# Cross attention of layer 0: TensorE's turn written in another order (scores in four runs, query projection first), and the query copies ahead of the exponentials

## Chip, cores, metric

The kernel runs on one Trainium2 chip, on all 8 cores at once. Every core has its own TensorE (PE in the rows), VectorE (DVE), ScalarE (ACT), GpSimd (POOL) and SyncE (SP). The stages that matter here are computed by each core for all tokens, and nothing in them waits for another core. The metric is the device time of the slowest core, in microseconds.

## The reference

A decoder of two layers over x of shape (32, 64, 512). Each layer is self attention, cross attention and a feed forward, each with a residual and a layer norm behind it. The change lies in the cross attention of layer 0. It takes 512 "time" positions and 64 channels in 8 heads of 8, and each position sees a window of 16 positions of the context:

```python
q = _pointwise(Wq, bq, x)
k = _pointwise(Wk, bk, cond)
v = _pointwise(Wv, bv, cond)
k = jnp.pad(k, ((0, 0), (0, 0), (pad_left, pad_right)))
v = jnp.pad(v, ((0, 0), (0, 0), (pad_left, pad_right)))
idx = jnp.arange(T)[:, None] + jnp.arange(W)[None, :]
k_win = k[:, :, idx].reshape(B, H, hd, T, W)
v_win = v[:, :, idx].reshape(B, H, hd, T, W)
dots = jnp.einsum('bhdt,bhdtw->bhtw', qh, k_win) * scale
attn = jax.nn.softmax(dots, axis=-1)
out = jnp.einsum('bhtw,bhdtw->bhdt', attn, v_win)
out = out.reshape(B, C, T)
return _pointwise(Wo, bo, out)
```

## The kernel before

The 2048 rows of x are 16 tiles (NT = 16) of 128 rows. The function `attentions0` does the self attention of layer 0 and then, in the same block, its cross attention. Each engine has its own program, written out by hand as a loop over turns, and semaphores tie the engines together; there is no scheduler. One turn `t` of the cross attention works on several tiles at once: the scores and softmax of tile t+1, the projections of the query and the key of tile t+2 and of the value of tile t, the turned probabilities of tile t, the weighted sum ("attend") and head selection of tile t-1, and the output projection and residual of tile t-2.

TensorE's work in a turn, by the lines of the profile:

- L887, L892, L896 (`project_q`, `project_k`, `project_v`) and L961 (`cross_output`): one float32 matmul each of 512 columns. A float32 matmul shows as two MATMUL records. These four are called long below.
- L916: a bfloat16 matmul that writes the window mask ("band") into a bank of scores; two per half of the heads.
- L922 (`cross_scores`): 64 float32 matmuls of 32 columns per half (g = 0, 1) of the heads, which is 128 records. Small.
- L952 (`cross_attend`): 64 float32 matmuls of 64 columns per phase (0 and 1), 128 records. Small. Phase 0 of tile t-1 is cut in two halves around the value projection.
- L933 (16 transposes of probabilities) and L904 (8 transposes of values).
- L355 and L358: in every second turn, at its end, transposes of a piece of the feed forward's weights ("block"), which are prepared in this stage on the side.

VectorE's turn is: `cross_softmax_a` for g = 0 (L1283 maximum, L1287 subtraction), the residual L1312 and the layer norm's moments (L137 to L141), `cross_softmax_a` for g = 1, block work (L306 to L317 in one turn, L401, L332 and L334 in the next), `own_heads` of phase 0 (L1306, three instructions), `cross_softmax_b` (L1292, L1297), `ends` (L1317, L1318) and `own_heads` of phase 1. ScalarE copies the projections out of PSUM (L1109 four query copies, one per head of a quarter; L1117 key; L1123 value), does the exponentials (L1136), the copies of turned probabilities (L1144) and values (L1130), and the first head of each phase (L1152).

Waits that the change touches: phase 1 of `cross_attend` waits for `own_heads` of phase 0 (`o_step`), since both use the same PSUM tile. `cross_turn_probs` waits for the subtraction of tile t+1 (`centred`), since the turned probabilities overwrite its scores. The four projections, the turned values and the blocks share two banks of PSUM in the order that `USES` lists; each use waits until the use two places ahead of it has been emptied, by `keep_q` (ACT), `keep_k` (ACT), `keep_v` (ACT) or, for the output projection "y", by the residual on DVE.

## Time and profile before

| | value |
|---|---|
| time, median of 3 runs | 1308.96 us (1307.13 to 1310.77) |
| the profiled execution's own time | 1318.67 us |
| its span on the slowest core (core 0) | 1316.7 us |
| spans of the 8 cores in it | 1292.6 to 1316.7 us |
| mean granted TensorE clock, core 0 | 0.859 |
| mean granted TensorE clock, cores 1 to 7 | 0.864 to 0.893 |
| busy on core 0: PE, DVE, ACT, POOL | 1086.2, 987.0, 658.4, 385.2 us |

The profiled execution's time is 1.97 us over its span, which is what lies around the first and the last instruction. A granted clock of 1.00 stands for TensorE's upper level, 2.4 GHz, and 0.50 for the lower one, 1.2 GHz. The cross attention of layer 0 lies between about 304 us and 625 us of the span.

### The profile page before, as it was taken

The numbers are of one execution on the slowest core, as the hardware profiler recorded it, in microseconds if no ns is written. First come the engines' busy times: TensorE is split into PE (matmuls) and PEld (weight loads), VectorE is DVE, ScalarE is ACT, GpSimd is POOL, SyncE is SP. The second block draws the span as 40 slices with busy tenths as digits, with TensorE's granted clock in tenths as the row PEclk, the third lists the DMA queues.
The fourth block names the chain that finished last, engine by engine and source line by source line (L and its number), as shares of the span: only waits on it lengthen the run. The fifth ranks groups of instructions, "written<-read, shape, count | busy, mean of one in ns | idle before, by whom it ended". The sixth has DMA issues, their size and how long they took to land. (4 is left out here: it accounts for less than half of the span.)

```text
span 1316.7 us, 34332 instructions; the slowest of 8 cores (1292.6 to 1316.7 us)
## 1 busy us (share of the span) xinstructions
PE 1086.2 (82%) x14970; PEld 685.1 (52%) x14970; DVE 987.0 (75%) x1462; ACT 658.4 (50%) x962; POOL 385.2 (29%) x301
## 2 busy tenths in 40 slices
PE   2799999978999999988399999996636998956477
PEld 1466666645666666665244444443333765624464
DVE  2788888875688777776667549998983598879764
ACT  2355555564565555554122239997952455423121
POOL 0355555551333232433100012222650011114410
PEclk9798888998989787888599999997857999977689
DMA  6111111131121111100201012243427557412100
GB/s 148 30 51 45 42 49 49 37 80 57 47 71 60 62 46 58 52 20 19 81 25 41 1 48 101 96 138 123 160 72 206 152 171 232 153 42 52 53 10 17
DMA packets 55425, 98.50 MB, mean 75 GB/s; under 512 B 14476, under 2 KB 17644, under 8 KB 53900
## 3 DMA queue, kind: packets, MB, share of 16 engines
q1 hardware_dynamic: 55276, 96.31, 23.7%
q8 instruction: 118, 1.93, 0.6%
q14 instruction: 31, 0.25, 0.1%
HBM read 75.58 MB, written 20.71 MB: 73 GB/s over the span
## 5 line engine op out<-in xcount | busy, mean ns | idle before, releaser
L1803 PE MATMUL f0g_ps_w<-f0x_xqT,f0u_wgu 128*128 128x512 f16 (+1 forms) x1056 | 232.6, 381 | 5.3 <-ACT f0g_up L1865 4.0
L1803 PEld LDWEIGHTS f0g_ps_w<-f0x_xqT,f0u_wgu 128*128 128x128 f16 (+1 forms) x1056 | 105.6, 101 | 127.6 <-ACT f0g_up L1865 5.9
L1424 POOL TENSOR_TENSOR a_pr<-a_pr,a_cross_rs 128x1024 f32<-128x1024 f32 x32 | 60.5, 1912 | 156.6 <-DVE a_cross_rs L1297 156.6
L2082 POOL TENSOR_SCALAR f_inner<-f0g_gate_count,f0g_gate_par 128x512 f32<-128x512 uint16 (+1 forms) x44 | 33.9, 771 | 213.5 <-ACT f0g_gate_count L1855 213.5
L1136 ACT ACTIVATE a_pr<-a_sc 128x1024 f32<-128x1024 f32 x32 | 33.9, 1059 | 111.0 <-DVE a_sc L1287 110.9
L922 PEld LDWEIGHTS a_ps_s<-a_kp,a_full 32*64 32x64 f32 x4096 | 74.7, 150 | 27.7 <-issue 27.7
L922 PE MATMUL a_ps_s<-a_kp,a_full 32*64 32x32 f32 x4096 | 79.7, 233 | 10.9 <-issue 10.8
L811 PE MATMUL a_ps_qkv<-a_w_all,f0w_wd 128*128 128x512 f16 (+1 forms) x384 | 75.1, 359 | 14.7 <-DVE f0w_wd L57 14.7
L1283 DVE TENSOR_REDUCE a_cross_mx<-a_ps_s 128x32 f32<-128x1024 f32 x32 | 39.1, 1222 | 53.1 <-PE a_ps_s L922 53.1
L1844 ACT ACTIVATE f_inner<-f0g_ps_w 128x512 f32<-128x512 f32 (+1 forms) x44 | 26.3, 598 | 90.5 <-PE f0g_ps_w L1803 90.5
L811 PEld LDWEIGHTS a_ps_qkv<-a_w_all,f0w_wd 128*128 128x128 f16 x384 | 40.4, 106 | 46.7 <-issue 20.0
L1968 DVE TENSOR_REDUCE f0g_gate_ends<-f_inner 128x1 f32<-128x512 f32 (+1 forms) x44 | 30.1, 684 | 45.6 <-ACT f_inner L1844 45.5
L1306 DVE SCALAR_TENSOR_TENSOR a_w_all<-a_ps_r,a_head_mask,a_w_all 128x256 f32<-128x256 f32 x96 | 46.4, 483 | 17.9 <-ACT a_w_all L1152 15.3
L1417 POOL TENSOR_TENSOR a_pr<-a_pr,a_rs 128x2048 f32<-128x2048 f32 x16 | 58.0, 3623 | 3.8 <-DVE a_rs L1271 3.8
L880 PE MATMUL a_ps_r<-a_w_all,f0w_wd 128*128 128x512 f16 x192 | 50.0, 416 | 6.7 <-ACT f0w_wd L1056 6.7
L157 POOL TENSOR_TENSOR a_rstd<-a_ve,keep_m_half 128x1 f32<-128x1 f32 x32 | 17.6, 550 | 115.1 <-DVE a_ve L141 115.1
L1090 ACT ACTIVATE a_pr<-a_sc 128x2048 f32<-128x2048 f32 x16 | 30.7, 1916 | 38.2 <-DVE a_sc L1262 38.2
L2521 PE MATMUL m_ps_w<-m_xT,m_wq 128*128 128x256 f16 x384 | 46.5, 280 | 0.0
L2572 PE MATMUL m_ps_yo<-h_out_weights,m_aT 128*128 128x512 f16 x192 | 44.1, 387 | 2.9 <-DVE m_aT L57 2.9
L1109 ACT ACTIVATE a_full<-a_ps_qkv,a_q_bias,a_head_mask 128x512 f32<-128x512 f32 x64 | 44.5, 774 | 3.5 <-PE a_ps_qkv L887 3.0
L1258 DVE TENSOR_REDUCE a_mx<-a_ps_s 128x32 f32<-128x2048 f32 x16 | 36.7, 2291 | 12.3 <-PE a_ps_s L846 12.2
L1406 POOL TENSOR_TENSOR f0w_wd<-f0w_wd 128x512 f32<-128x512 f32 x16 | 20.3, 1269 | 79.4 <-DVE f0w_wd L1251 79.4
(337 smaller groups left out, 2726.8 us busy)
## 6 DMA issues: line engine op xcount, KB each, us to landing
up_scratch<-f0g_up SPq DMA_DIRECT2D x40, 256.0 KB, 2.5
f0x_xqT<-up_scratch SPq DMA_DIRECT2D x10, 1024.0 KB, 4.8
x_after<-a_xn SPq DMA_DIRECT2D x32, 256.0 KB, 2.2
h_stage<-in_latent_q SPq DMA_DIRECT2D x8, 1024.0 KB, 7.8
h_stage<-in_latent_o SPq DMA_DIRECT2D x8, 1024.0 KB, 8.7
a_xt<-in_x SPq DMA_DIRECT2D x16, 256.0 KB, 3.3
a_xt<-x_after SPq DMA_DIRECT2D x16, 256.0 KB, 2.8
f0u_xg<-x_after SPq DMA_DIRECT2D x16, 256.0 KB, 2.6
```

Source lines behind the costliest of these rows:

```text
L811: mm = pe.matmul(ps_qkv[:, lo:hi], xT[:, m, c, :], w_all[:, n, c, lo:hi], start=(c, m, n) == products[0], stop=(c, m, n) == products[-1])
L880: mm = pe.matmul(bank("y", turn).rearrange("p c n -> p (c n)"), oT[:, m, c, :], w_all[:, n, c, NW:], start=(c, m, n) == products[0], stop= ...
L922: mm = pe.matmul(cross.ps_s[64 * u:64 * u + 64, r, n, :], cross.q[part, turn % 2, 2 * n + u, :, :].rearrange("p h a -> p (h a)"), cross.kp ...
L1109: ins = nc.scalar.activation(cross.q[:, turn % 2, :, h, :], cross.bank("q", turn).rearrange("p (n a) -> p n a", a=cross.W), ACT.Identity, ...
L1258: nc.vector.tensor_reduce(mx[:, :], scores, AX.X, ALU.max).then_inc(mx_ready, 1)
L1283: nc.vector.tensor_reduce(cross.per_row(cross.mx, g), cross.pair(cross.ps_s, g), AX.X, ALU.max).then_inc(cross.mx_ready, 1)
L1306: nc.vector.scalar_tensor_tensor(cross.own(phase), cross.found(h), cross.head_mask[:, h:h + 1], cross.own(phase), ALU.mult, ALU.add).then_ ...
L1417: nc.gpsimd.tensor_tensor(part, part, rs[:, :].unsqueeze(2).broadcast_to([P, NH, S]), ALU.mult).then_inc(probs_ready, 1)
L1424: nc.gpsimd.tensor_tensor(part, part, cross.per_row(cross.rs, g).unsqueeze(2).broadcast_to([P, 2 * cross.SLOTS, cross.SPAN]), ALU.mult).th ...
L1803: mm = pe.matmul(ps_w[0:r, bank, :], wgu[:, a, m, c, it * P:it * P + r], xqT[:, g, b, c, :], start=(c, a, b) == products[0], stop=(c, a, b ...
L2521: mm = pe.matmul(b[:, r * STEP:(r + 1) * STEP], pieces.wq[:, g % 2, m, c, h * HD1:(h + 1) * HD1], xT[:, n, c, :], start=(c, m, n) == produ ...
L2572: mm = pe.matmul(ps_y[:, t, :], aT[:, m, r, 2 * t:2 * t + 2, :].rearrange("p b q -> p (b q)"), pieces.wo[:, g % 2, n, r, :], start=g == 0 ...
```

## The change

It changes the order of code for TensorE and ScalarE; no instruction is added or removed on any engine, and VectorE, GpSimd and the DMA queue keep theirs. The masks become a function of their own, `cross_masks`, and `cross_scores` gets a third argument, `half`: it issues 32 of the 64 score matmuls of a half of the heads. The query projection moves to the start of the turn, ahead of the output projection, and `USES` follows it. On ScalarE the four query copies (`keep_q`) move ahead of the first exponential.

```diff
-    USES = (("y", -2), ("q", 2), ("k", 2), ("v", 0), ("va", 0), ("vb", 0))
+    USES = (("q", 2), ("y", -2), ("k", 2), ("v", 0), ("va", 0), ("vb", 0))
...
-                def cross_scores(turn, g):
-                    if g == 0:
-                        pe.wait_ge(cross.q_ready, turn)
-                        pe.wait_ge(cross.k_ready, turn)
-                        if turn > 1:
-                            pe.wait_ge(cross.centred, 2 * (turn - 1))
+                def cross_masks(turn, g):
+                    if g == 0 and turn > 1:
+                        pe.wait_ge(cross.centred, 2 * (turn - 1))
                     if turn > 2:
                         pe.wait_ge(cross.pT_ready, 2 * (turn - 3) + g + 1)
                     for r in (2 * g, 2 * g + 1):
                         pe.matmul(cross.ps_s[:, r, :, :], ident16[:, :], cross.band16[:, :].unsqueeze(1).broadcast_to([P, cross.SLOTS, cross.SPAN]),
                                   start=True, stop=False)
-                    for n in range(cross.SLOTS):
+
+                def cross_scores(turn, g, half):
+                    if g == 0 and half == 0:
+                        pe.wait_ge(cross.q_ready, turn)
+                        pe.wait_ge(cross.k_ready, turn)
+                    for n in range(cross.SLOTS // 2 * half, cross.SLOTS // 2 * (half + 1)):
...
-                    mm.then_inc(cross.scored, 1)
+                    if half == 1:
+                        mm.then_inc(cross.scored, 1)
...
                 for t in cross.TURNS[2:]:
-                    if cross.real(t + 1):
-                        cross_scores(t + 1, 0)
-                    if cross.real(t - 2):
-                        cross_output(t - 2)
                     if cross.real(t + 2):
                         project_q(t + 2)
                     if cross.real(t + 1):
-                        cross_scores(t + 1, 1)
+                        cross_masks(t + 1, 0)
+                        cross_scores(t + 1, 0, 0)
+                        cross_masks(t + 1, 1)
+                        cross_scores(t + 1, 0, 1)
+                    if cross.real(t - 2):
+                        cross_output(t - 2)
+                    if cross.real(t + 1):
+                        cross_scores(t + 1, 1, 0)
                     if cross.real(t + 2):
                         project_k(t + 2)
-                    if cross.real(t - 1):
-                        cross_attend(t - 1, 0, 0)
+                    if cross.real(t + 1):
+                        cross_scores(t + 1, 1, 1)
                     if cross.real(t):
                         project_v(t)
                     if cross.real(t - 1):
+                        cross_attend(t - 1, 0, 0)
                         cross_attend(t - 1, 0, 1)
...
-                    if cross.real(t + 1):
-                        cross_exps(t + 1, 0)
                     if cross.real(t + 2):
                         keep_q(t + 2)
                     if cross.real(t + 1):
+                        cross_exps(t + 1, 0)
                         cross_exps(t + 1, 1)
```

The two calls ahead of the loop, for tile 1, are written with the new functions too (masks, then both halves), in their old places.

On TensorE, from the last small matmuls of a turn (phase 1 of the attend) to the transposes of the next turn, the order before is:

```order
L952 MATMUL a_ps_r<-a_w_all 32x64 x64
L916 MATMUL a_ps_s<-a_band,a_ident 128x512 x2
L922 MATMUL a_ps_s<-a_kp,a_full 64x32 x64
L961 MATMUL a_ps_qkv<-a_w_all,a_wts 128x512
L887 MATMUL a_ps_qkv<-a_xt,a_wts 128x512
L916 MATMUL a_ps_s<-a_band,a_ident 128x512 x2
L922 MATMUL a_ps_s<-a_kp,a_full 64x32 x64
L892 MATMUL a_ps_qkv<-f0u_xg,a_wts 128x512
L952 MATMUL a_ps_r<-a_pT,a_w_all 32x64 x32
L896 MATMUL a_ps_qkv<-a_more_ct,a_wts 128x512
L952 MATMUL a_ps_r<-a_pT,a_w_all 32x64 x32
L933 MATMUL a_ps_s<-keep_ident,a_pr 128x128 x16
```

The same stretch of TensorE's program in the changed kernel (its lines 913, 924, 955, 964 and 936 are 916, 922, 952, 961 and 933 of before) is:

```order
L955 MATMUL a_ps_r<-a_w_all 32x64 x64
L887 MATMUL a_ps_qkv<-a_xt,a_wts 128x512
L913 MATMUL a_ps_s<-a_band,a_ident 128x512 x2
L924 MATMUL a_ps_s<-a_kp,a_full 64x32 x32
L913 MATMUL a_ps_s<-a_band,a_ident 128x512 x2
L924 MATMUL a_ps_s<-a_kp,a_full 64x32 x32
L964 MATMUL a_ps_qkv<-a_w_all,a_wts 128x512
L924 MATMUL a_ps_s<-a_kp,a_full 64x32 x32
L892 MATMUL a_ps_qkv<-f0u_xg,a_wts 128x512
L924 MATMUL a_ps_s<-a_kp,a_full 64x32 x32
L896 MATMUL a_ps_qkv<-a_more_ct,a_wts 128x512
L955 MATMUL a_ps_r<-a_pT,a_w_all 32x64 x64
```

The query projection and the second pair of masks now stand ahead of the end of the scores of g = 0, the scores of g = 1 lie in two runs around the key projection, and phase 0 of the attend is one run of 64 behind the value projection.

On ScalarE, a turn of before from its first exponential to the first head of phase 0:

```order
L1136 ACTIVATE a_pr<-a_sc 128x1024
L1109 ACTIVATE a_full<-a_ps_qkv,a_q_bias,a_head_mask 128x32x16 x4
L1136 ACTIVATE a_pr<-a_sc 128x1024
L1117 ACTIVATE a_kp<-a_ps_qkv,a_bias 128x512
L1123 ACTIVATE a_full<-a_ps_qkv,a_bias 128x512
L1152 ACTIVATE a_w_all<-a_ps_r,a_head_mask 128x256
```

The same stretch of the changed kernel (its lines are those of before plus 11):

```order
L1120 ACTIVATE a_full<-a_ps_qkv,a_q_bias,a_head_mask 128x32x16 x4
L1147 ACTIVATE a_pr<-a_sc 128x1024 x2
L1128 ACTIVATE a_kp<-a_ps_qkv,a_bias 128x512
L1134 ACTIVATE a_full<-a_ps_qkv,a_bias 128x512
L1163 ACTIVATE a_w_all<-a_ps_r,a_head_mask 128x256
```

The four query copies moved from between the two exponentials to the start of the turn.

## Rows read from the trace of the kernel before

**Rows 1.** Busy time of all engines, and the instruction queue's packets (the page)

```profile
PE 1086.2 (82%) x14970; PEld 685.1 (52%) x14970; DVE 987.0 (75%) x1462; ACT 658.4 (50%) x962; POOL 385.2 (29%) x301
...
q8 instruction: 118, 1.93, 0.6%
```

**Rows 2.** Stretches: us, busy of PE, PEld, DVE, ACT, POOL, clock, DMA

```profile
348.44:585.97 237.53, 217.53 (x6638) 152.70 (x6634) 186.87 (x256) 137.51 (x205) 79.88 (x61) 0.87 0.16 52
424.30:441.40 17.10, 17.10 (x319) 10.53 (x312) 10.18 (x16) 6.64 (x9) 4.35 (x4) 0.50 0.11 35
421.36:445.67 24.31, 23.44 (x561) 15.89 (x557) 17.25 (x27) 12.60 (x20) 7.51 (x6) 0.65 0.13 44
528.52:544.39 15.87, 15.20 (x551) 11.03 (x549) 13.32 (x17) 10.33 (x17) 5.74 (x6) 1.00 0.13 37
```

**Rows 3.** PE in order of time, 415 to 426 us: start, length, line

```profile
415.11 0.29 PE L952 MATMUL a_ps_r<-a_w_all 32*32 32x64 f32 x2 [1.01 <-issue]
415.34 1.12 PE L896 MATMUL a_ps_qkv<-a_more_ct,a_wts 128*128 128x512 f32 x2
416.39 0.85 PE L952 MATMUL a_ps_r<-a_w_all 32*32 32x64 f32 x64
417.18 1.97 PE L933 MATMUL a_ps_s<-keep_ident,a_pr 128*128 128x128 f32 x16
418.98 1.04 PE L904 MATMUL a_ps_qkv<-keep_ident,a_full 128*128 128x128 f32 x8
419.95 1.48 PE L952 MATMUL a_ps_r<-a_w_all 32*32 32x64 f32 x128
421.36 0.60 PE L916 MATMUL a_ps_s<-a_band,a_ident 128*128 128x512 bf16 x2
421.89 0.67 PE L922 MATMUL a_ps_s<-a_kp,a_full 32*64 32x32 f32 x32
423.32 2.01 PE L922 MATMUL a_ps_s<-a_kp,a_full 32*64 32x32 f32 x96 [0.76 <-issue]
425.26 2.08 PE L961 MATMUL a_ps_qkv<-a_w_all,a_wts 128*128 128x512 f32 x2
```

**Rows 4.** Waits of TensorE, 300 to 625 us: total, times, longest

```profile
PE a_ps_s L922 <- issue: 10.8, 10, 1.8
...
PE a_ps_r L952 <- issue: 9.4, 11, 1.2
...
PE a_ps_r L952 <- DVE a_w_all L1306: 2.4, 6, 0.9
```

**Rows 5.** PE in order of time, 449 to 454 us

```profile
449.51 1.13 PE L961 MATMUL a_ps_qkv<-a_w_all,a_wts 128*128 128x512 f32 x2
450.47 1.02 PE L887 MATMUL a_ps_qkv<-a_xt,a_wts 128*128 128x512 f32 x2
451.33 0.59 PE L916 MATMUL a_ps_s<-a_band,a_ident 128*128 128x512 bf16 x2
451.86 2.07 PE L922 MATMUL a_ps_s<-a_kp,a_full 32*64 32x32 f32 x128
453.85 1.12 PE L892 MATMUL a_ps_qkv<-a_more_ct,a_wts 128*128 128x512 f32 x2
```

**Rows 6.** DVE in order of time, 449 to 462 us

```profile
449.62 1.23 DVE L1283 TENSOR_REDUCE a_cross_mx<-a_ps_s 128x32 f32<-128x1024 f32 x1 [2.45 <-PE a_ps_s L922]
...
452.02 0.74 DVE L1312 SCALAR_TENSOR_TENSOR a_y<-a_ps_qkv,a_bias,a_xt 128x512 f32<-128x512 f32 x1
...
453.99 1.23 DVE L1283 TENSOR_REDUCE a_cross_mx<-a_ps_s 128x32 f32<-128x1024 f32 x1
...
456.39 1.58 DVE L401 TENSOR_TENSOR a_rnd<-a_nat,a_inv 128x1376 f32<-128x1376 f32 x1
...
459.71 1.52 DVE L1306 SCALAR_TENSOR_TENSOR a_w_all<-a_ps_r,a_head_mask,a_w_all 128x256 f32<-128x256 f32 x3
```

**Rows 7.** PE in order of time, 326 us: TensorE's longest wait for the query copies

```profile
326.95 2.08 PE L896 MATMUL a_ps_qkv<-f0u_xg,a_wts 128*128 128x512 f32 x2 [3.77 <-ACT a_full L1109]
```

More of the change, by code:

```diff
@@ L1006, in _ @@
                 pe.wait_ge(pT_ready, NT)
-                cross_scores(1, 0)
+                cross_masks(1, 0)
+                cross_scores(1, 0, 0)
+                cross_scores(1, 0, 1)
                 attend(NT)
-                cross_scores(1, 1)
+                cross_masks(1, 1)
+                cross_scores(1, 1, 0)
+                cross_scores(1, 1, 1)
                 output(NT)
                 for t in cross.TURNS[2:]:
-                    if cross.real(t + 1):
-                        cross_scores(t + 1, 0)
-                    if cross.real(t - 2):
-                        cross_output(t - 2)
                     if cross.real(t + 2):
```

## The prediction

> **What bounds the kernel now.** I read the page first, for the share of each engine, then the stage in stretches, then TensorE and VectorE in order of time through single turns, then the waits. No instruction is added or removed, so only waits, fetch stalls and the clock can change the time.
>
> On core 0 twelve turns, from 348.44 to 585.97 us, took 237.5 us, 19.8 us each; TensorE was busy for 217.5 us of it and VectorE for 186.9 [rows 2]. A turn at full clock with hardly a stall took only 15.87 us, one that was mostly at the lower level 24.31 us [rows 2]. So TensorE sets the pace, and three things lie on top of its work.
>
> First, the clock. It was 0.87 on average over the twelve turns [rows 2]. With levels of 1.00 and 0.50 this is 2 x 0.13 x 237.5 = 62 us at the lower one. Rows 3 show what the engine did before it fell: from 419.95 to 425.26 us it ran nothing but small matmuls, one pair of masks and a stall, and the lower level began at 424.30. That stretch lasted 17.1 us although TensorE was busy for all of it [rows 2], with small runs and single long matmuls in turn. I read that a long small-matmul run with a gap lets the clock fall, and that an even mix of small and long ones does not bring it back.
>
> Second, instruction stalls, 10.8 us in 10 stalls at the scores and 9.4 us in 11 at the attend, marked "issue" [rows 4]. They come on a grid. From the stall that ends at 415.11 to the one that ends at 423.32 there are 2+2+64+16+8+128+2+32 = 254 records, 2 x 127 [rows 3]. The instruction queue brought 118 packets for 2 x 14970 TensorE instructions [rows 1], 254 instructions or 127 matmuls each. The 127 records ahead of the stall at 423.32 are 93 of the attend (93/128 of 1.41 us), two masks (0.53) and 32 scores (0.7): 2.3 us, and then 0.76 us of stall. The 127 ahead of those hold a long matmul and 24 transposes, take 5.2 us, and end without a stall [rows 3]. A block that lasts under about 3.5 us is therefore not covered by the fetch of the next.
>
> Third, VectorE's chain, which is the hidden bound. From the end of the scores of g = 0 (449.62) it runs maximum and subtraction, residual and moments, the second maximum and subtraction, block work (456.39), and own heads from 459.71 for 1.52 us, to 461.23, without a hole [rows 6]. That is 11.6 us. Only then may TensorE start phase 1 of the attend; it waited there 2.4 us in 6 times [rows 4]. TensorE's own work over the same stretch, by starts, is output 0.96, query 0.86, masks 0.53, scores 1.99 [rows 5], key and value 1.05 each, two halves of attend 0.8 each, transposes 1.80 and 0.97 [rows 3]: 10.9 us. So the two are already within a microsecond.
>
> **The change, part by part, over the twelve turns.** At full clock and without stalls a turn of before is the chain, 11.6, and what TensorE does between phase 1 and the end of the scores of g = 0: 1.41 + 0.53 + 1.99 = 3.9 [rows 3, 5]. That gives 15.5, and the measured 15.87 agrees. In the other parity the block work on VectorE is about 1 us shorter, TensorE's 10.9 us leads, and 8 to 11 block transposes come in, at 0.12 each as L904 [rows 3]: 16.0. The mean is 15.8, twelve turns 189 us. The stalls are 20.2 us in 321 us of the stage, so some 15 us in these turns. The rest, 237.5 - 189 - 15 = 33 us, I charge to the clock; its most would be half of 62, so about all of its low time was on the path.
>
> *The front gets longer: +18 us.* Query (0.86) and second masks (0.53) now stand between phase 1 and the end of the scores of g = 0 [rows 5]. VectorE's chain begins 1.4 us later, and behind it TensorE has only output 0.96, two score runs 1.0 each, key and value 1.05 each, attend 1.41, transposes 1.80 and 0.97, 9.2 us, against 11.6. In before these 1.4 us were covered by that chain; now they are bare, and the cover left, 2.4 us, is idle. Six turns lose 1.4 us. In the other six before was bound by TensorE at 10.9; the chain there, through ScalarE's first head as well, I put at 11.0 (between 10.5, the chain less 1.1 us of block work, and 11.6), so 1.5 us. Sum 17.4, say 18; bounds 12 (10.5 in six turns) and 21.
>
> *Fewer fetch stalls: -12 us.* In the new front every block of 127 holds a query projection or masks. Counted down the new order on the 127 grid, a block that ends in the front lasts 3.8 us and more, except where it ends in phase 1 shortly after the new wait, about three times at 1.0 us. Stalls in the single run of phase 0 fall into the 2.4 us of slack. So 15 us become 3. Bounds: all 15 gone, or half of them left, -15 and -7. The Trainium skill, Runtime: NRT & Kernel Launch, "Instruction fetch mechanics", says that instructions come in 16 KiB blocks of 256 and that crossing a block is mostly hidden. The first half agrees with the 254 of [rows 1]; of the second this trace shows the opposite, with the 20.2 us of [rows 4]. By that half this term would be nothing and the median 1308.
>
> *The clock: 33 us become 18, -15 us.* The 5 us run that lets it fall (phase 1, masks, 64 scores, stall) is cut by the query projection, and what follows, masks, scores, masks, scores, is 3.0 us between two long matmuls. But the slack opens a new one. Of the 2.4 us, about 0.5 falls earlier: the transposes wait for the second subtraction, 6.8 us into the chain (449.62 to 456.39) against 6.5 us of TensorE's work, and the turned values for ScalarE. 1.9 is left right before phase 1: idle 1.9 and small 1.4 make 3.3 us without a long matmul. In rows 3 it was 5.3 us, so I expect a fall there in about half of the six longer turns, and one more elsewhere: four instead of seven low stretches. Price: a turn that stays low costs 24.3 - 16.9 (15.87 and a microsecond of block transposes) = 7.4 us [rows 2]; one of 3.4 to 6.8 us about 2. Half and half is 4.7 us, four are 18. The new mix has no two long matmuls side by side, which speaks for the long kind. Bounds 0 and 52 (seven, all long).
>
> *Outside the twelve turns: -5 us.* In the first turn the value projection waited 3.77 us for the query copies [rows 7]. They now come ahead of the exponentials and the query projection ahead of the scores, which leaves the next wait, for the first tile's probabilities, so -3 of 3.77. The last two turns of scores lose a stall or a low stretch, -2; bounds 0 and -8 together.
>
> The copies ahead of the exponential cost nothing: at a turn's start ScalarE waits for the subtraction, which comes 5 us and more after the query projection (masks and scores of g = 0, 3.0, and the two passes over them, 2.4 [rows 5, 6]). The four copies fit in there; without this cover the exponential would be late by what doesn't fit, and after it the sum of probabilities, which has a turn to spare. The two banks change hands too: the key projection now waits for the query copies, the value projection for the residual, both done about a microsecond earlier.
>
> Sum: +18 - 12 - 15 - 5 = -14 us on the profiled 1318.67, which gives 1304.7. The runs' median lies 9.7 us under the profiled time, so 1295; I say 1296.
>
> **The rivals.**
> (a) The forecast, chance 0.45: 1283 to 1305.
> (b) Slower. The wait before phase 1 lets the clock fall as often as now, seven times, and the even mix holds it down until the transposes each time: 7 x 7.4 = 52 us in place of 33. +18 - 12 + 19 - 5 = +20, so 1329. For it: the 17 us stretch in which TensorE never idled; against: a turn at the low level has no slack, so two such turns can't follow each other. It decides from 32 us of clock loss on, four long falls and one short. Chance 0.22.
> (c) The clock never falls: -33 - 12 - 5 + 18 = -32, 1277. Against it is the new idle time. Chance 0.10.
> (d) Nothing that can be measured: as many low stretches as now, of the same mixed kind, and the saved stalls only pay for VectorE's late start: +18 - 12 - 5 = +1, 1310. If the fetch stalls only change place as well, 1322. For it: VectorE's chain is as long as before. Chance 0.23.
>
> **How the numbers follow.** A change of 0.3% (3.9 us) is about what a measurement of this kernel can tell from none. Faster takes nearly all of (a), all of (c) and a fifth of (d): 0.57. Same is most of (d)'s middle and the edge of (a): 0.17. Slower is (b) and the rest of (d): 0.26. The range must reach past (d) and takes in half of (b)'s way: 1281 to 1320; the forecast's own is 1283 to 1305.
>
> **What the changed profile would show.** Right: TensorE's waits for own heads ahead of phase 1 grow from 2.4 us to over 15; "issue" at the scores falls from 10.8 to under 3 us; the clock over the stage rises from 0.87 to about 0.92; full-clock turns last some 17.3 us, not 15.9. No wait of the value projection for query copies in the first turn. Wrong: if TensorE doesn't wait at phase 1, my +18 is too high and the gain larger; if the low stretches are longer than 10 us and as many as now, (b) holds; if issue stalls stay at 20 us, the 127 grid was read wrongly.

## The result, and the profile after

| | before | after |
|---|---|---|
| median of the runs | 1308.95 us (20 runs) | 1318.41 us (20 runs) |
| ratio, 95% interval | | 1.0059 (1.0035 to 1.0083) |
| profiled execution's time, span of its slowest core | 1318.67, 1316.7 (core 0) | 1311.75, 1309.8 (core 5) |

The ratio is taken over the runs in the chip's fast state alone and the medians over all 20, so it is not their quotient. The change makes the kernel slower by 0.6%, about 8 us, where 1296 us was forecast. The two profiled executions show the opposite, because the one of before was slow for its kernel and the one of after quick for its own. Everything below rests on more profiles of both.

The page after, busy time and the instruction queue, answers to [rows 1]:

```profile
PE 1056.2 (81%) x14970; PEld 666.7 (51%) x14970; DVE 984.4 (75%) x1462; ACT 655.5 (50%) x962; POOL 385.1 (29%) x301
...
q8 instruction: 118, 1.93, 0.6%
```

The work is the same; TensorE is busy for 30 us less, since it spent less of this execution at a lowered clock. Most of that, 252.3 against 228.7 us busy, lies ahead of the changed stage: there six cores of the profile of before were granted 0.81 for some 158 us, and no core of this one was. The waits of TensorE between 300 and 625 us on core 5 (total, times, longest) answer to [rows 4]:

```profile
PE a_ps_r L955 <- DVE a_w_all L1316: 12.2, 11, 2.2
...
PE a_ps_r L955 <- issue: 7.4, 7, 1.5
...
PE a_ps_s L924 <- issue: 1.7, 3, 1.0
...
PE a_ps_qkv L887 <- ACT a_w_all L1141: 1.5, 1, 1.5
```

L924 is the scores and L955 the attend of after. Stalls "issue" fell from 20.2 to 9.1 us in these two lines, and the wait for own heads (L1316) rose from 2.4 to 12.2, where over 15 was forecast. These are single cores of single executions, and the 2.4 leaves out a last wait of 2.2 us at 627 us, just behind that window, whose counterpart the 12.2 contains. Over the whole stage the means over the cores and all profiles of both kernels are 17.2 and 9.9 us of stalls, and 5.5 us in 8 and 11.1 us in 11 waits for own heads: both steps came, the second smaller than forecast. One turn of after at full clock, TensorE in order of time (start, length, line, records, idle time ahead in brackets), answers to [rows 5]:

```profile
469.79 1.48 PE L955 MATMUL a_ps_r<-a_pT,a_w_all 32*32 32x64 f32 x128 [0.83 <-DVE a_w_all L1316]
471.24 1.15 PE L358 MATMUL a_ps_qkv<-keep_ident,a_rnd 128*128 128x128 f32 x8
472.58 0.55 PE L358 MATMUL a_ps_qkv<-keep_ident,a_rnd 128*128 128x128 f32 x3 [0.20 <-ACT a_whole L416]
473.15 1.10 PE L887 MATMUL a_ps_qkv<-a_xt,a_wts 128*128 128x512 f32 x2
474.09 0.59 PE L913 MATMUL a_ps_s<-a_band,a_ident 128*128 128x512 bf16 x2
474.61 1.13 PE L924 MATMUL a_ps_s<-a_kp,a_full 32*64 32x32 f32 x64
475.68 0.60 PE L913 MATMUL a_ps_s<-a_band,a_ident 128*128 128x512 bf16 x2
476.21 1.13 PE L924 MATMUL a_ps_s<-a_kp,a_full 32*64 32x32 f32 x64
477.28 1.13 PE L964 MATMUL a_ps_qkv<-a_w_all,a_wts 128*128 128x512 f32 x2
...
489.00 1.31 PE L955 MATMUL a_ps_r<-a_w_all 32*32 32x64 f32 x109 [1.42 <-DVE a_w_all L1316]
491.61 0.63 PE L955 MATMUL a_ps_r<-a_w_all 32*32 32x64 f32 x19 [1.30 <-issue]
492.17 2.07 PE L887 MATMUL a_ps_qkv<-a_xt,a_wts 128*128 128x512 f32 x2
```

and VectorE in the same turn, which answers to [rows 6]:

```profile
477.41 1.23 DVE L1293 TENSOR_REDUCE a_cross_mx<-a_ps_s 128x32 f32<-128x1024 f32 x1 [2.34 <-PE a_ps_s L924]
...
481.72 1.22 DVE L1293 TENSOR_REDUCE a_cross_mx<-a_ps_s 128x32 f32<-128x1024 f32 x1
...
484.11 1.58 DVE L401 TENSOR_TENSOR a_rnd<-a_nat,a_inv 128x1376 f32<-128x1376 f32 x1
...
487.43 1.52 DVE L1316 SCALAR_TENSOR_TENSOR a_w_all<-a_ps_r,a_head_mask,a_w_all 128x256 f32<-128x256 f32 x3
```

The ring that sets the turn is in these rows. The scores of g = 0 end at 477.34, VectorE runs to 488.95 without a hole (11.6 us), and 0.05 us later phase 1 of the attend starts. What TensorE issues between the end of phase 1 (471.27) and the end of those scores is added to every turn; below it is called the front.

The stretches of after (us, busy of PE, PEld, DVE, ACT, POOL, clock, DMA) answer to [rows 2]: the turn behind the one above, the low stretch in it, and the turn above.

```profile
484.25:511.43 27.18, 24.20 (x549) 15.54 (x549) 17.76 (x22) 13.03 (x19) 7.05 (x5) 0.61 0.18 58
490.50:514.40 23.90, 22.79 (x429) 14.79 (x429) 14.04 (x23) 9.15 (x13) 7.05 (x5) 0.50 0.10 31
465.62:484.25 18.63, 17.10 (x560) 11.94 (x560) 15.33 (x23) 11.79 (x20) 6.19 (x5) 1.00 0.14 45
```

In the first of the three TensorE waited 1.42 us ahead of phase 1 of the attend and 1.30 us for instructions near its end; the clock fell at 490.50, inside the second hole, and came back after 23.90 us, of which TensorE was busy for 22.79.

**Four profiles against three.** The experiments below brought more profiles of both kernels. The clock is the mean over the eight cores of the granted clock between 340 and 560 us; twice its distance from 1, times 220 us, is the time at the lower level. Stage is from the first mask to the end of the last output projection, mean over the cores, and so are its parts: up to the transposes of tile 2, eleven turns, the rest.

| | clock | low us | stage | first | eleven turns | last |
|---|---|---|---|---|---|---|
| before, first profile | 0.896 | 46 | 322.0 | 38.6 | 211.1 | 72.2 |
| before, second | 0.904 | 42 | 314.9 | 37.5 | 209.0 | 68.4 |
| before, third | 0.908 | 41 | 317.1 | 38.5 | 208.0 | 70.6 |
| after, first profile | 0.939 | 27 | 320.8 | 40.3 | 208.6 | 71.9 |
| after, second | 0.883 | 51 | 330.3 | 40.2 | 218.2 | 71.9 |
| after, third | 0.874 | 55 | 331.4 | 39.5 | 219.4 | 72.6 |
| after, fourth | 0.904 | 42 | 328.1 | 39.2 | 215.7 | 73.2 |

The means are 318.0 and 327.7 us, +9.7, of which the eleven turns are +6.1, the first part +1.6 and the last +2.0. Behind the stage both kernels take the same: 682 to 687 and 686 to 688 us.

Half of the low time is the most that it can cost, as work at half speed takes twice as long; where TensorE would have waited, it costs less. A straight line through the eleven turns of all cores against their low time (24 cores of before, 32 of after) puts one low microsecond at 0.45 us before (standard error 0.04) and 0.38 us after (0.01). The eleven turns without any low time are then 190 and 199 us, and the low time costs 19 and 17 us.

### The profile page after: what moved, and what is told of

Read it like the earlier page. It is cut to its first block and busy times, and to the rows that moved or that the text cites. A ratio compares the mean times of both kernels' runs of the same rounds, so it can differ in the third digit from the quotient of the medians.

```text
span 1309.8 us, 34332 instructions; the slowest of 8 cores (1292.3 to 1309.8 us)
## 1 busy us (share of the span) xinstructions
PE 1056.2 (81%) x14970; PEld 666.7 (51%) x14970; DVE 984.4 (75%) x1462; ACT 655.5 (50%) x962; POOL 385.1 (29%) x301
## 5 line engine op out<-in xcount | busy, mean ns | idle before, releaser
L924 PEld LDWEIGHTS a_ps_s<-a_kp,a_full 32*64 32x64 f32 x4096 | 76.3, 151 | 42.5 <-issue 42.3
L924 PE MATMUL a_ps_s<-a_kp,a_full 32*64 32x32 f32 x4096 | 83.6, 234 | 1.7 <-issue 1.7
L811 PE MATMUL a_ps_qkv<-a_w_all,f0w_wd 128*128 128x512 f16 (+1 forms) x384 | 69.1, 339 | 15.9 <-DVE f0w_wd L57 15.9
L1316 DVE SCALAR_TENSOR_TENSOR a_w_all<-a_ps_r,a_head_mask,a_w_all 128x256 f32<-128x256 f32 x96 | 46.3, 482 | 12.9 <-ACT a_w_all L1163 10.3
L880 PE MATMUL a_ps_r<-a_w_all,f0w_wd 128*128 128x512 f16 x192 | 45.3, 387 | 7.0 <-ACT f0w_wd L1067 7.0
L1101 ACT ACTIVATE a_pr<-a_sc 128x2048 f32<-128x2048 f32 x16 | 30.7, 1917 | 39.5 <-DVE a_sc L1272 39.3
L859 PE MATMUL a_ps_s<-keep_ident,a_pr 128*128 128x128 f32 x256 | 31.6, 277 | 13.6 <-DVE a_sc L1272 13.6
L2294 POOL TENSOR_TENSOR f_wg<-f_full,f_wg 128x1376 f16<-128x1376 f32 x4 | 11.7, 2914 | 104.6 <-ACT f_wg L2289 104.6
```

Source lines behind the costliest of these rows:

```text
L811: mm = pe.matmul(ps_qkv[:, lo:hi], xT[:, m, c, :], w_all[:, n, c, lo:hi], start=(c, m, n) == products[0], stop=(c, m, n) == products[-1])
L880: mm = pe.matmul(bank("y", turn).rearrange("p c n -> p (c n)"), oT[:, m, c, :], w_all[:, n, c, NW:], start=(c, m, n) == products[0], stop= ...
L924: mm = pe.matmul(cross.ps_s[64 * u:64 * u + 64, r, n, :], cross.q[part, turn % 2, 2 * n + u, :, :].rearrange("p h a -> p (h a)"), cross.kp ...
L1316: nc.vector.scalar_tensor_tensor(cross.own(phase), cross.found(h), cross.head_mask[:, h:h + 1], cross.own(phase), ALU.mult, ALU.add).then_ ...
```

## The experiments

Times stand as ratio to the kernel before with the 95% interval. Lines of each kernel are its own.

**The kernel before again.**

> The kernel before, once more, for the spans of all cores and for a profile without the stretch at clock 0.81 that its first profile shows in the self attention. All theories: ratio 1.000 within 0.3%. Stage of cross attention about 322 us on the mean of the 8 cores, twelve turns near 19 us each, as in the first profile, since the clock of that stage was 1.00 or 0.50 there too. If the loss of the changed kernel lies in this stage (theory A), its runs and this one's differ there by 5 us and more on the slowest core; if it lies behind the stage (theory B: the later stages are slower by chance or by when their transfers start), this profile's part behind the stage is 5 us shorter than that of the changed kernel (682 against 688 us on the mean of the cores).

0.9987 (0.9958 to 1.0016), stage 314.9 us. The same kernel came out within 0.1% of itself, with an interval that holds 1, so the ratio of 1.0059 is hardly a chance of the measurement. The first profile of before was 7 us longer in the stage than this one, and 9 us longer ahead of it (301.4 against 292.5 us), where it had the clock of 0.81; behind the stage this one took 686.5 us and not the 682 that theory B needed.

**Query projection first, scores left in one run per half.** Of before, with `USES`, the query projection and the query copies as in the change:

```diff
                 for t in cross.TURNS[2:]:
+                    if cross.real(t + 2):
+                        project_q(t + 2)
                     if cross.real(t + 1):
                         cross_scores(t + 1, 0)
                     if cross.real(t - 2):
                         cross_output(t - 2)
-                    if cross.real(t + 2):
-                        project_q(t + 2)
```

> Only one part of the change: query projection first in TensorE's turn, bank order with it, query copies ahead of the exponentials; the scores stay in one run of 64 for each half of the heads. Theory A (the new front, and TensorE's wait for VectorE's own heads behind it, take back what fewer falls of the clock give): the front grows by the query projection alone, 0.86 us, so waits ahead of phase 1 lie between the two kernels, 5 to 8 us in all; the query projection cuts the run that lets the clock fall, so low stretches are 3 to 5 per core and not 7; ratio 0.998 to 1.004. Rival R (the cutting in four runs does the good and the query order the harm): instruction stalls at the scores stay near 10 us, the clock stays at 0.87, ratio 1.004 to 1.010.

1.0001 (0.9985 to 1.0017). The stalls at the scores fall from 10.3 to 5.2 us over the stage (means over the cores) and the falls of the clock from seven to 3.4 a core by this edit alone, and it gains nothing. This is what theory A said.

**Four runs, query projection left behind the output projection.** The change without its `USES`, its query projection and its copies.

> The other part: scores in four runs with both pairs of masks ahead of the second run, output projection, query projection, key and value projection between them, but the query projection in its old place behind the output projection and the query copies behind the first exponential. Theory A: the front grows by 0.53 us of masks alone, and query and output stand side by side, which brings the clock back sooner; but phase 1, masks, 32 scores, masks, 32 scores are one run of 5 us without a long matmul, so the clock falls as often as before (6 to 7 times), with fewer stalls at the scores (under 5 us); ratio 0.996 to 1.003. Rival R: the four runs alone keep the clock up (3 falls per core), ratio 0.990 to 0.996.

1.0135 (1.0094 to 1.0176), the stage 332.6 us: slower than either theory allowed. Its waits between 335 and 560 us, slowest core:

```profile
PE a_ps_s L924 <- issue: 5.5, 6, 1.7
PE a_ps_qkv L896 <- ACT a_full L1120: 5.1, 6, 0.9
...
PE a_ps_qkv L892 <- DVE a_y L1323: 2.2, 6, 0.4
```

In this order cutting the scores harms: VectorE's second maximum waits 1.1 us on average for scores that output, query and key projection now delay (in the changed kernel, where the query projection stands elsewhere, it waits 0.1 us or less), and the value projection waits for the query copies.

**Own heads ahead of the block work.** The change, with `own_heads(t - 1, 0)` ahead of the block work on VectorE and `first_heads(t - 1, 0)` ahead of the second exponential on ScalarE.

> The changed kernel, with VectorE's own heads of phase 0 ahead of the block work and ScalarE's first head of phase 0 ahead of the second exponential. Theory A: TensorE's waits for own heads ahead of phase 1 (12.2 us in the profile of the changed kernel) fall under 3 us, full-clock turns from 18.3 to 17.0 us, and with the idle time goes the fall of the clock behind it, so 1 to 2 low stretches per core; the stage is 12 to 20 us shorter and the ratio to before 0.985 to 0.995. Theory B (the loss is outside the stage): the stage gets shorter by no more than 5 us, or the ratio stays at 1.003 and over.

1.0088 (1.0063 to 1.0113), so theory A failed. The number is theory B's, but its reason is not: the loss lies in the stage (323.4 us against 318.0 of before). TensorE's wait for own heads is gone, and these stand in its place (335 to 560 us):

```profile
PE a_ps_r L955 <- issue: 8.6, 8, 1.8
...
PE a_ps_qkv L904 <- ACT a_full L1134: 5.2, 8, 0.8
```

VectorE's part, from the end of the first half's scores to the end of the own heads, is 8.9 us in place of 11.4, yet phase 1 starts 1.7 us later than they end. Other limits, ScalarE's value copy and the fetch among them, lie close behind this one.

**The attention whole behind the value projection.** The query-first kernel, with phase 0 no longer cut; run twice.

```diff
-                    if cross.real(t - 1):
-                        cross_attend(t - 1, 0, 0)
                     if cross.real(t):
                         project_v(t)
                     if cross.real(t - 1):
+                        cross_attend(t - 1, 0, 0)
                         cross_attend(t - 1, 0, 1)
```

> The kernel of the run with the query projection first (scores still in one run per half), and one more piece of the change: the attention of the first half is issued in one piece of 64 matmuls behind the value projection, where it had 32 on either side of it. Theory A, the attention's place costs: those 64 matmuls now stand together on the line that waits for VectorE and, without the value projection between them, in one long run of small matmuls; then most of the 6 us that lie between that kernel and the changed one is here, and it takes 1312 to 1315 us, with 7 to 12 us of waits of the attention for VectorE in eleven turns. Theory B, the splitting of the second half's scores costs (the output, key and value projections each cut a run of small matmuls): then this is within 2 us of the query-first kernel, 1306 to 1310 us, ratio 0.999 to 1.002, and the attention waits no more than it does there (about 13 us by both of the forms of the wait).

1.0006 (0.9967 to 1.0045), as theory B said; where the attention stands costs nothing that can be measured.

**The change with the attention cut again.**

> The changed kernel with the value projection put back between the two halves of the first attention, so that the key projection alone cuts the second half's scores. Theory A (the attention's place costs): 1308 to 1311 us, ratio 1.000 to 1.002. Theory B (cutting the scores costs, and the value projection no longer lies behind them): 1313 to 1319 us, ratio 1.004 to 1.009, nearly that of the changed kernel, and the waits for VectorE stay within 3 us of its 12.

1.0021 (0.9981 to 1.0061): inconclusive, it excludes neither theory.

**The change with the key projection behind the scores.**

```diff
                         cross_scores(t + 1, 1, 0)
+                        cross_scores(t + 1, 1, 1)
                     if cross.real(t + 2):
                         project_k(t + 2)
-                    if cross.real(t + 1):
-                        cross_scores(t + 1, 1, 1)
```

> The changed kernel with the key projection behind the scores' last run in place of inside it, so that the second half's scores are issued in one run of 32 again; the second masks and the whole attention stay as changed. Theory B (the cut scores cost): 1307 to 1311 us, ratio 0.999 to 1.002, because the second row maximum on VectorE starts up to one key projection (0.9 us) earlier in each of 12 turns. Theory A (the attention's place costs): 1314 to 1320 us, ratio 1.004 to 1.009, as the changed kernel. If both are right in part it lies between, 1311 to 1314 us.

0.9999 (0.9956 to 1.0042). The number is theory B's, though the interval overlaps the changed kernel's (1.0035 to 1.0083). Its reason is not seen: the turn at full clock is as long as the changed kernel's (table below), and the second maximum did not wait there either. The one profile has less low time, 33 us in eleven turns against 44, and no other difference was found.

**Query first, and own heads ahead of the block work on VectorE alone.**

> The query-first kernel with one more edit, on VectorE alone: the head sums of the first attention half go ahead of the block work of the previous layer's weights in VectorE's order. Theory C, VectorE's chain sets the turn: the waits of the attention for VectorE (about 13 us in eleven turns there) fall to 3 us or less and the kernel takes 1297 to 1302 us, ratio 0.992 to 0.996. Theory D, the chain is only one of several limits that lie within 1 us of each other: the waits vanish, others of ScalarE's copies and of instruction fetch come in their place, the block work now delays the row sum behind it, and the kernel takes 1305 to 1312 us, ratio 0.998 to 1.003.

1.0146 (1.0107 to 1.0185), worse than either theory. VectorE now stands idle for ScalarE's first head, 35.7 us in 11 turns on the slowest core; 66 of 227 us were at the lower clock, against 36 of 206 in the query-first kernel.

**Four kernels side by side.** The changed kernel again; the change with the second masks behind the output projection; the attention-whole kernel again; and that one with the next query projection moved from the start of the turn into TensorE's wait ahead of phase 1 (its four copies move behind ScalarE's second first head):

```diff
-    USES = (("q", 2), ("y", -2), ("k", 2), ("v", 0), ("va", 0), ("vb", 0))
+    USES = (("y", -2), ("k", 2), ("v", 0), ("va", 0), ("vb", 0), ("q", 3))
...
                         turn_v(t)
+                    if cross.real(t + 3):
+                        project_q(t + 3)
                     if cross.real(t - 1):
                         cross_attend(t - 1, 1, 0)
```

> The changed kernel itself once more, beside the three other kernels of this group on one chip. If the loss is real it shows again: 1.003 to 1.009 of the kernel before, with a stage of 319 to 323 us between the first mask and the last output projection, averaged over the cores, where the kernel before had 315 in its undisturbed profile. If the first measurement was a chance of the chip, the ratio is 1.000 within 0.003.

1.0057 (1.0009 to 1.0105): the loss is there again, with a stage of 330.3 us, longer than the 319 to 323 expected.

> The changed kernel with one piece undone: the two mask matmuls of the second half (0.53 us together) stand behind the output projection again, no longer ahead of the first half's last scores. Theory E, VectorE's chain starts at the end of the first half's scores and closes the turn, so whatever TensorE issues ahead of that end lengthens every turn: the middle turns at full clock shorten by 0.4 to 0.6 us each, 5 to 9 us in 15 turns, and the ratio is 0.998 to 1.002. Theory F, the masks are covered and the cost is that of cutting the second half's scores by the key projection and putting the value projection behind them: nothing changes, the ratio stays at that of the changed kernel, 1.003 to 1.009.

1.0068 (1.0028 to 1.0108). Theory E failed here as I had used it, and the ratio is theory F's. The front falls by 0.63 us, but the masks now delay the second half's scores, and VectorE waits 0.3 us on average for them. The turn is 0.31 us shorter with weight transposes and not shorter without them, and the time shows no gain.

> The kernel with the query projection first, the scores in one run per half and the attention's first half whole behind the value projection, once more, beside the changed kernel on one chip. It differs from the changed kernel in two places alone: the second masks stand behind the output projection, and the key projection behind the scores. If the cost of the change lies in these two it is 0.998 to 1.002 of the kernel before and 4 to 8 us under the changed kernel of this group; if it lies in the part that both have (query first, attention whole), both have the same ratio within 0.003.

0.9978 (0.9941 to 1.0016). It and the changed kernel differ by the early masks and the cutting key projection alone: 0.8% on one chip.

> The kernel with the query projection first and the scores in one run per half, with the next turn's query projection taken from the front of the turn (0.9 us ahead of the first scores) and put one turn earlier into TensorE's wait for VectorE ahead of the second attention half; its four copies on ScalarE move behind the second first-head pass. Theory E (the front of the turn counts in full): the waits of the attention for VectorE shrink from 7.5 to under 3 us, the front is 0.9 us shorter in each of 12 turns, and the kernel takes 8 to 12 us less than the same kernel without the move: ratio 0.990 to 0.994. Theory G, several limits lie together: the projection waits for ScalarE's copy of the turned values before it and holds up the attention behind it, and the run of masks and scores at the turn's front, now without a long matmul ahead of it, lowers the clock more often: ratio 1.000 to 1.010.

1.0483 (1.0422 to 1.0545), far outside of both theories. Its waits at the projection and at a weight block, 340 to 560 us, and the whole stretch on the slowest core:

```profile
PE a_ps_qkv L887 <- ACT a_w_all L1130: 16.6, 9, 2.4
...
PE a_ps_qkv L355 <- ACT a_full L1109: 7.3, 3, 2.7
```

```profile
340.00:560.00 220.00, 191.16 (x4904) 132.91 (x4908) 140.62 (x190) 102.07 (x150) 56.84 (x42) 0.70 0.15 47
```

The projection waits 1.8 us each time for ScalarE's copy of the turned values, and in every second turn the block transposes wait up to 2.9 us for the query copies. TensorE is idle for 3.3 us in a turn (mean over the cores), where before has 1.5 and after 1.7. The clock is 0.70 over the stretch, 155 of 270 us in eleven turns at the lower level, and at most half of these 155 us is its price. The front also has no long matmul any more, as theory G said; which of the two keeps the clock down is not separated.

**Masks of the first half in the gap, and three more profiles.** The attention-whole kernel with the next turn's first masks ahead of phase 1:

```diff
                         turn_v(t)
+                    if cross.real(t + 2):
+                        cross_masks(t + 2, 0)
                     if cross.real(t - 1):
                         cross_attend(t - 1, 1, 0)
```

> The kernel of the attention-whole run (query first, scores in one run per half), with the masks of the next turn's first half moved from the front of the turn into TensorE's wait for VectorE ahead of the second attention half. Theory E (a turn is VectorE's chain of 11.1 to 11.5 us plus what TensorE issues between the end of the attention and the end of the first half's scores): the front falls from 5.3 to 4.8 us and from 4.2 to 3.7, the middle turns at full clock last 0.5 us less, twelve turns 6 us, ratio 0.994 to 0.997. Theory G, the clock takes it back: the wait ahead of the attention is broken up, but the front holds one long matmul and 2 us of small ones only, and the low stretches grow as in the run with the query in the gap; ratio 1.000 or more.

1.0107 (1.0029 to 1.0185): the number is theory G's. A turn with weight transposes is 0.50 us shorter at full clock, as theory E says (table below), the other turns are not, and the clock takes back more, 57 us low in eleven turns. TensorE on core 7:

```profile
380.09 1.15 PE L904 MATMUL a_ps_qkv<-keep_ident,a_full 128*128 128x128 f32 x8 [0.28 <-ACT a_full L1128]
381.45 0.59 PE L913 MATMUL a_ps_s<-a_band,a_ident 128*128 128x512 bf16 x2 [0.21 <-ACT a_pT L1149]
382.02 1.41 PE L956 MATMUL a_ps_r<-a_w_all 32*32 32x64 f32 x121
385.15 0.31 PE L956 MATMUL a_ps_r<-a_w_all 32*32 32x64 f32 x7 [1.73 <-issue]
385.39 1.38 PE L887 MATMUL a_ps_qkv<-a_xt,a_wts 128*128 128x512 f32 x2
386.70 3.64 PE L926 MATMUL a_ps_s<-a_kp,a_full 32*64 32x32 f32 x128
```

The gap is filled. Counted back from the stall, 121 records of the attend, two masks and four transposes make a block of 127 that took 2.8 us; TensorE then stood for 1.73, and the scores behind it run at half speed (3.64 for 2.07).

> One more profiled execution of the changed kernel, for the clock between 340 and 560 us alone, where its two profiles so far show 0.94 and 0.87 as the mean over the cores. Theory H, the change gives back no clock on average: the four profiles of the changed kernel and the three of the kernel before (0.90 and 0.90 so far) have the same mean within 0.02. Theory I, it gives back what the prediction said and the low one was a chance: this one is 0.93 or more.

> One more profiled execution of the kernel before, for the same mean clock between 340 and 560 us. By both theories it is 0.89 to 0.91; the kernel before has seven falls a core at the same places, nearly all of them short, and so little that a chance can change. A value outside of 0.87 to 0.93 would say that the two earlier profiles were no measure of it.

> As the earlier look at the changed kernel in this group: theory H 0.90 on average over all its profiles, single ones between 0.87 and 0.94 as the few falls that there are last one turn or are over in under 7 us; theory I 0.93 or more.

0.874, 0.908 and 0.904. Theory H: over all profiles the clock is 0.900 after and 0.903 before. The third value of before lies where it was expected.

**The ring in all of them.** Means over the turns at full clock of all cores. The first three columns are of the turns that hold the weight transposes and L401 (30 to 145 turns each): front; VectorE's chain from the end of the first half's scores to the end of the own heads; and from the end of phase 1 to its next start, which is their sum and what lies between the engines. The last column is the same stretch in the other turns (9 to 100 each; before left only 4 of 144 at full clock, with a fetch stall in each).

| | front | chain | phase 1 to phase 1 | other turns |
|---|---|---|---|---|
| before | 4.24 | 11.44 | 15.82 | 15.42 |
| query first | 5.21 | 11.38 | 16.66 | 15.10 |
| attention whole | 5.22 | 11.36 | 16.63 | 15.06 |
| masks in the gap | 4.71 | 11.33 | 16.13 | 15.36 |
| masks behind | 5.18 | 11.70 | 16.94 | 15.64 |
| changed | 5.81 | 11.38 | 17.25 | 15.62 |
| key behind | 5.85 | 11.37 | 17.27 | 15.45 |
| four runs alone | 4.67 | 12.60 | 17.33 | 16.09 |

The chain moves only where the second half's scores come late.

## Why the prediction was wrong

*The front, +18 us: right in its mechanism, and near in size.* In the turns with weight transposes it grew at full clock by 1.57 us and the turn by 1.43, against 1.4 and 1.5 forecast. The query projection costs 0.97 of it (query-first kernel), where 0.86 was forecast. In the other turns the two kernels can't be compared at full clock, for want of such turns in before. TensorE waits for own heads in nearly every turn, 11.1 us in the stage on the mean of the cores, where over 15 was foreseen. Turns without low time last 18.0 us on average between transposes against 17.3 in before; the forecast had 17.3 for after. In these turns the ring closes in all eight kernels; that the time follows it is seen in most, and not in the key-behind kernel.

*Fetch stalls, -12 us: too large.* The 20.2 and 9.1 us are of one core each. On the mean over cores and profiles, scores and attend stalled for 13.3 us in eleven turns of before and for 5.9 after, so 7.4 us were saved where 11 had been counted; it lies at the small end of the bounds, -15 and -7. The step had taken one core of one execution for the kernel, and forecast 3 us left where 5.9 stayed.

*These two together, +6 us.* Eleven turns, less half of the low time, are 187.6 us before (188.3, 187.0 and 187.6 by profile) and 193.3 after (194.9, 192.2, 192.0 and 194.1): +5.7, about what was forecast. With the cost of the low time from the line through all cores they are 190 and 199, so +9. What is left for the front is 13 to 16 us of the 16.5 that eleven turns of the forecast hold. That the sum fits at half the low time is in part luck, as a front at the small end and stalls that were saved less cancel.

*The clock, "33 us become 18, -15 us": this step failed, and it turned the sign.* The low time of the mean core did not fall at all: 43.5 us in eleven turns before, 44.3 after.
First, the 33 us were core 0's. It had 62 us at the lower level in twelve turns [rows 2] and two stretches of 17.1 us. Over 24 cores in three profiles of before there are 166 low stretches in the middle turns, and only five of 17 us or more. The mean core's 43.5 us cost 19 us by the line, 22 at most, and not the 30 that eleven turns of the forecast hold. I had taken the slowest core of one execution for the kernel.
Second, what was left costs 17 us by the line, 22 at most, so the clock gave back 2 us or nothing. The falls did become fewer, from seven to 3.1, 3.2, 3.6 and 3.5 a core, against four forecast, and 82 of 108 begin in phase 1 or at the query projection behind it, where the new idle time is. But 59 of 108 last 17 us or more, up to 23.9, and a turn with one takes 24 to 28 us. The stretch at 490.50 shows it: full work in an even mix of small and long matmuls, all of it at 0.50. I priced such a turn at +7.4 us; it costs 27.18 - 18.63 = 8.6. This is rival (b)'s mechanism in half as many falls, at rival (d)'s size: (d), with the clock term at nothing, gave 1310, and is the nearest of the four.
That the one profile of after showed 0.94 was luck; by itself it would have confirmed the step. The Trainium skill, TensorE: Matmul & The Clock Gate, section "HAM oscillation — how this bites in real kernels", lays falls of the clock to waits of TensorE between its groups of matmuls. This case agrees in part: the fall at 490.50 begins in idle time, but its holes are 1.4 and 1.3 us, shorter than the waits of that section's example. What follows is no wait: TensorE was busy for 22.79 of 23.90 us and stayed at the lower level.

*Outside the twelve turns, -5 us: wrong, +3.6 outside of eleven.* The wait of the value projection for query copies [rows 7] did vanish. In its place the query projection, first in the order of the banks, waits in the first turn for ScalarE's copy of turned values:

```profile
326.01 1.10 PE L887 MATMUL a_ps_qkv<-a_xt,a_wts 128*128 128x512 f32 x2 [1.51 <-ACT a_w_all L1141]
```

And the longer front counts in the turns outside the twelve too, at up to 1.5 us each, which the sum had left out. The two are enough for the 3.6 us; no run takes them apart.

*The base.* The runs' median was taken 9.7 us under the profiled time, and that held. But the profiled execution was long for two reasons: 6 to 9 us ahead of the changed stage, at the clock of 0.81 (301.4 us to the first mask, against 292.5 and 295.4 in the other two profiles), and 5 to 7 us in the stage; behind it, it was 4 us shorter. Terms worked out from this long stage were then subtracted from the median.

With what was measured the sum is +6 (front and stalls), 0 (clock), +4 (outside), or by the line +9, -2 and +4: 10 us, against 9.7 between the stages and 8 between the times.

What stays open: why the clock comes back after under 7 us in nearly all falls of before and only after 20 in nearly half of those of after. The orders differ in what follows the fall, single runs of 128 records there, 64 and a long matmul in turn here, but the query-first kernel, whose scores are not cut, also has long stretches. No run isolates it. The loss of the changed kernel against the attention-whole kernel, 0.8% or 10 us on one chip, is met by the ring: 0.6 us in either kind of turn, some 9 us in 15 turns. Whether the masks or the key projection make it can't be said. By the ring it is the masks, but the kernel with the early masks and the key projection behind has the changed kernel's ring and gave 0.9999, and the one with the late masks and the cutting key projection gave 1.0068, with intervals of 0.4%. No kernel tried here beats the one before by more than the measurement can tell.

## What to carry to other kernels

When a turn is a ring through two engines, write down what each engine issues between its two ends: an instruction moved into that piece costs about its length in every turn that this ring sets, even on an engine that waits elsewhere in the turn, and one moved out may hand the gain back to the clock. Price a clock loss, and a stall too, by the mean of all cores over several executions, never from the slowest core of one. Few falls are no gain in themselves: ask how long the work behind each keeps the clock down.

## What the runs showed that was not expected

- The granted clock of one kernel's stage scatters from execution to execution: 0.94, 0.88, 0.87 and 0.90 after, while before holds 0.896 to 0.908. From core to core too, few long falls scatter more than many short ones: the low time in eleven turns goes from 14 to 86 us after, from 31 to 58 before.
- One misplaced projection raised TensorE's idle time to 3.3 us a turn and left the front without a long matmul; TensorE was then at the lower level for 155 of 270 us, and the kernel 4.8% slower.
- A fetch stall can be moved, and be dearer where it lands: 1.73 us in the attend when the 127 records ahead of it took 2.8 us. Together these are 4.5 us, so the "about 3.5 us" that the prediction gives for a block whose fetch is covered is no fixed limit.
- A low microsecond costs less than half a microsecond where the engine has waits that take it up: 0.38 us after, 0.45 before.
